# Low parts in halves, dense products moved into the packing time, and zero products, in an embedding-interaction tower

## The edit

Each low part is made by two operations, over the first and the second half of its chunks. The banks of the look-ups are swapped, so that the last couple goes to `look_ps`. The dense products of tile 0 go into the last look-up, behind its fifth chunk; those of the other tiles to the head of the tile's turn, behind all of its Gram products, and `layer3` of the tile before goes behind the turns of the next. Products of zeros stand ahead of the first look-up and in the last packing. `N1_DVE` goes from 3 to 2, so VectorE and ScalarE each save two of layer 1's four outputs. The last turn of tile 3 goes into layer 1 of tile 2. ScalarE makes the same four one-hot chunks as before; their row numbers, and how they are told, are written in another way. `ids_in` shares memory with `w2_sb`, and the load of the dense weights is issued earlier.

```diff
-N1_DVE = N1 - 1
+N1_DVE = N1 // 2
+
+WARM = [1, 1, 1, 2]
...
-            return look_ps if c % 2 == 0 else mlp_ps
+            return mlp_ps if c % 2 == 0 else look_ps
...
-            def dense(t, ns):
-                for n in ns:
+            def warm(n):
+                for _ in range(n):
+                    nc.tensor.matmul(turn_ps[:, 0, 0:2 * P], zeros[:, 0:P], zeros[:], start=True, stop=True)
+
+            def dense(t):
+                if t == 0:
+
+                    pe.wait_ge(look_saved, COUPLES - 1)
+                    pe.wait_ge(x_landed, 16)
+                    pe.wait_ge(wx_landed, 16)
+                for n in range(N1):
...
+                    if t == 0 and c == 2:
+                        pe.wait_ge(look_saved, COUPLES)
...
-                    if c == PAIR_CHUNKS - 1 and n >= N1_DVE - 1:
+                    if c == PAIR_CHUNKS - 1 and n % N1_DVE == N1_DVE - 1:
...
+            pe.wait_ge(zeros_ready, 1)
+            warm(WARM[0])
             pe.wait_ge(pick_ready, 1)
             pe.wait_ge(flat_ready, 1)
             widen(0)
+            warm(WARM[1])
             widen(1)
+            warm(WARM[2])
             look_up(0)
...
+            between[4] = [lambda: dense(0)]
             look_up(5, between)
-            pe.wait_ge(look_saved, COUPLES)
-            pe.wait_ge(x_landed, 16)
-            pe.wait_ge(wx_landed, 16)
...
-            dense(0, range(N1))
...
                 if t > 0:
-                    layer3(t - 1)
+                    dense(t)
                 if not last:
                     turn(t + 1, 2)
+                if t + 2 < TILES:
                     turn(t + 1, 3)
+                if t > 0:
+                    layer3(t - 1)
+                if last:
+                    warm(WARM[3])
                 turn_pairs(t)
...
+                elif t + 2 == TILES:
+
+                    layer1(t, sums[:6])
+                    turn(t + 1, 3)
+                    layer1(t, sums[6:8])
+                    pe.wait_ge(pairs_saved[2], t + 1)
+                    gram(t + 1, 0)
+                    layer1(t, sums[8:])
+                    gram(t + 1, 1)
+                    pe.wait_ge(y_saved, t)
+                    layer2(t, range(0, 2))
+                    gram(t + 1, 2)
+                    layer2(t, range(2, N1))
+                    gram(t + 1, 3)
...
-                    layer2(t, range(0, 3))
-                    if t + 2 < TILES:
-                        turn(t + 2, 0)
+                    layer2(t, range(0, 2))
+                    turn(t + 2, 0)
                     gram(t + 1, 2)
-                    layer2(t, range(3, N1))
-                    dense(t + 1, range(N1))
-                    if t + 2 < TILES:
-                        turn(t + 2, 1)
+                    layer2(t, range(2, N1))
+                    turn(t + 2, 1)
                     gram(t + 1, 3)
...
-                    nc.vector.tensor_tensor(low_of(i), table_of(i), high_of(i).bitcast(F32), ALU.subtract
-                                            ).then_inc(low_ready, 1)
+                    half = CHUNKS[c] // 2
+                    for ks in (slice(0, half), slice(half, CHUNKS[c])):
+                        ins = nc.vector.tensor_tensor(low_of(i)[:, ks, :], table_of(i)[:, ks, :],
+                                                      high_of(i)[:, ks, :].bitcast(F32), ALU.subtract)
+                    ins.then_inc(low_ready, 1)
...
+            nc.vector.memset(zeros[:], 0.0).then_inc(zeros_ready, 1)
...
-                nc.scalar.activation(h1[:, N1_DVE, :], mlp_ps[:, 1, h_cols[0]], ACT.Relu,
-                                     bias=b1_sb[:, N1_DVE:N1]).then_inc(h1_saved[1], 1)
+                for n in range(N1_DVE, N1):
+                    nc.scalar.activation(h1[:, n, :], mlp_ps[:, 1, h_cols[n % N1_DVE]], ACT.Relu,
+                                         bias=b1_sb[:, n:n + 1]).then_inc(h1_saved[1], 1)
```

More of the change, by code:

```diff
@@ L50 @@
 SPREAD = 2
-ACT_COUPLES = [1, 2, 3, 4]
+ACT_ROWS = {1: [7], 2: [7], 3: [9], 4: [9]}
 FIRST_GROUPS = [range(0, 4), range(4, 6)]
@@ L101, in by_act, with rows_made @@
 def by_act(c, k):
[L102 to L112, removed]
+    return k in ACT_ROWS.get(c, [])
+def rows_made(c, k, act):
+    return sum(by_act(a, b) == act for a in range(c + 1) for b in range(CHUNKS[a] if a < c else k + 1))
 def row_place(t, i):
@@ L134, in build @@
         ids_rows = sb("ids_rows", [P, NL + TILES * NG], I32)
-        row_ids_neg = sb("row_ids_neg", [P, 2])
-        ids_in = sb("ids_in", [2 * SPREAD, BATCH], I32)
+        row_ids_neg = sb("row_ids_neg", [P, 2, MAX_CHUNKS])
         ids_flat = sb("ids_flat", [2 * SPREAD, BATCH], F32R)
@@ L143, in build @@
         rows = sb("rows", [P, NL + HELD_TILES * NG, D])
+        zeros = sb("zeros", [P, 2 * P])
         known = sb("known", [P, KNOWN, BATCH])
@@ L154, in build @@
         y = sb("y", [1, BATCH])
+        ids_in = w2_sb[0:2 * SPREAD, 0:2, :].rearrange("p n m -> p (n m)").bitcast(I32)
         b1_sb = small_sb[:, 0:N1]
@@ L170, in build @@
         blank = sem("blank")
+        zeros_ready = sem("zeros_ready")
         consts_ready = sem("consts_ready")
@@ L240, in wide_dma @@
                 if c >= WIDE:
-                    sp.wait_ge(onehot_ready[0], dve_rows(c - WIDE, CHUNKS[c - WIDE] - 1))
-                    if c - WIDE in ACT_COUPLES:
-                        sp.wait_ge(onehot_ready[1], act_rows(c - WIDE))
+                    sp.wait_ge(onehot_ready[0], rows_made(c - WIDE, CHUNKS[c - WIDE] - 1, False))
+                    sp.wait_ge(onehot_ready[1], rows_made(c - WIDE, CHUNKS[c - WIDE] - 1, True))
                 n = FIELDS_OF[c] * BATCH
@@ L256, in _ @@
                     wide_dma(i // 2)
+                if i == 7:
+                    sp.dma_start(w1_sb[:, PAIR_CHUNKS, :], w1[:, PAIR_CHUNKS * H1:]).then_inc(wx_landed, 16)
             sp.dma_start(small_sb[:], small).then_inc(small_landed, 16)
-            sp.dma_start(w1_sb[:, PAIR_CHUNKS, :], w1[:, PAIR_CHUNKS * H1:]).then_inc(wx_landed, 16)
             sp.dma_start(w1_sb[:, 0:PAIR_CHUNKS, :].rearrange("p c n -> p (c n)"), w1[:, 0:PAIR_CHUNKS * H1]
@@ L277, in _ @@
             for i, n in enumerate((8, 10)):
-                nc.gpsimd.iota(row_ids_neg[:, i:i + 1], pattern=[[1, 1]], base=1 - n, channel_multiplier=-n,
+                nc.gpsimd.iota(row_ids_neg[:, i, 0:n], pattern=[[-1, n]], base=0, channel_multiplier=-n,
                                allow_small_or_imprecise_dtypes=True).then_inc(neg_ready, 1)
@@ L319, in row_made @@
                 if by_act(c, k):
-                    pe.wait_ge(onehot_ready[1], act_rows(c))
+                    pe.wait_ge(onehot_ready[1], rows_made(c, k, True))
                 else:
-                    pe.wait_ge(onehot_ready[0], dve_rows(c, k))
+                    pe.wait_ge(onehot_ready[0], rows_made(c, k, False))
             def look_up(c, between={}):
@@ L400, in layer2 @@
                 for n in ns:
[L401 to L404, removed]
+                    pe.wait_ge(h1_saved[n // N1_DVE], t * N1_DVE + n % N1_DVE + 1)
                     for m in range(N2):
@@ L538, in _ @@
             dve.wait_ge(ids_in_landed, 16)
-            copy(ids_flat[:], ids_in[:]).then_inc(flat_ready, 1)
+            copy(ids_flat[:], ids_in).then_inc(flat_ready, 1)
             dve.wait_ge(consts_ready, 3)
@@ L553, in _ @@
             copy = nc.scalar.copy
-            act.dma_start(ids_in[:], ids_onehot[0:2 * SPREAD * BATCH].rearrange("(n b) -> n b", b=BATCH)).then_inc(ids_in_landed, 16)
+            act.dma_start(ids_in, ids_onehot[0:2 * SPREAD * BATCH].rearrange("(n b) -> n b", b=BATCH)).then_inc(ids_in_landed, 16)
             table_dma(act, 1)
@@ L598, in save_y, with make_rows @@
                 copy(y[:, bass.ts(t, P)], look_ps[0:1, 0, P:2 * P]).then_inc(y_saved, 1)
-            def make_row(c):
-                k = CHUNKS[c] - 1
-                at = CHUNK0[c] + k
+            def make_rows(c):
                 if c < SPREAD:
-                    act.wait_ge(wide_ready, c + 1)
+                    act.wait_ge(wide_ready, SPREAD)
                 else:
                     act.wait_ge(wide_landed[c - SPREAD], 16)
[L608 to L614, removed]
+                n = samples(c).stop - samples(c).start
+                if c < COUPLES - 1:
+                    dist = gram_ps[:, :, samples(c)]
+                else:
+                    dist = dots[:].rearrange("p g q -> p (g q)")[:, 0:2 * n].rearrange("p (f b) -> p f b", f=2)
+                for k in ACT_ROWS[c]:
+                    at = CHUNK0[c] + k
+                    if rows_made(c, k, True) > 1:
+                        act.wait_ge(onehot_ready[1], rows_made(c, k, True) - 1)
+                    nc.scalar.activation(dist, wide_of(c), ACT.Abs,
+                                         bias=row_ids_neg[:, (CHUNKS[c] - 8) // 2, k:k + 1]).then_inc(dist_ready, 1)
+                    act.wait_ge(dist_ready, rows_made(c, k, True))
+                    if at >= RING:
```

(13 more changed lines are left out.)

## The program it belongs to

```python
e = jnp.stack([tbl_f[ids[:, f]] for f in range(26)], axis=1)      # 512 x 26 x 128
combined = jnp.concatenate([e, r_dense_x[:, None, :]], axis=1)    # 512 x 27 x 128
z = jnp.einsum('bfd,bgd->bfg', combined, combined)[:, TRIU_I, TRIU_J]
h = jnp.concatenate([z, r_dense_x], axis=1)                       # 512 x 479
h = jnp.maximum(h @ W_top1 + b_top1, 0.0)                         # 512
h = jnp.maximum(h @ W_top2 + b_top2, 0.0)                         # 256
y = h @ W_top3                                                    # 1
```

## Where the time went without the edit

| what | value |
|---|---|
| profiled execution, its own time | 111.49 us |
| its span | 109.7 us |
| PE, DVE, ACT, POOL busy | 97.6, 62.6, 54.3, 67.9 us |
| granted TensorE clock, all slices | 1.00 |
| low part of 128x1280, mean of 6 | 1484 ns |
| low part of 128x1024, mean of 6 | 1214 ns |
| DVE busy in 36 to 54 us | 17.74 of 18 us |
| PE busy in 36 to 54 us | 16.15 of 18 us |

### Profiler output for the unedited kernel

One profiled execution on the slowest core, in us unless ns is written; L12 is line 12 of the kernel. 1 busy time (PEld: TensorE's weight loads), 2 busy tenths in 40 slices (PEclk: granted clock), 3 DMA queues, 4 the chain that ended last, 5 costly groups with the idle time before them and its releaser, 6 DMA issues.

```text
span 109.7 us, 3454 instructions
## 1 busy us (share of the span) xinstructions
PE 97.6 (89%) x1526; PEld 82.4 (75%) x1526; DVE 62.6 (57%) x120; ACT 54.3 (50%) x69; POOL 67.9 (62%) x72
## 2 busy tenths in 40 slices
PE   0569999999998997996999789998999989996992
PEld 0226888888887995995888579986889858994970
DVE  2099899899889999999920340302602072306130
ACT  3489006767786395399352199324771162121112
POOL 3788787877777777778677776777767710000000
PEclk9999999999999999999999999999999999999999
DMA  2999998888887895121212211122111210000000
GB/s 43 326 408 389 372 402 273 285 277 241 319 267 259 215 395 191 48 60 39 57 48 61 69 49 51 54 58 66 54 49 54 60 42 0 6 6 6 0 0 1
DMA packets 5321, 15.35 MB, mean 140 GB/s; under 512 B 1749, under 2 KB 1749, under 8 KB 5306
## 3 DMA queue, kind: packets, MB, share of 16 engines
q1 hardware_dynamic: 3170, 10.53, 27.2%
q0 software_dynamic: 1984, 4.07, 12.7%
q10 hardware_dynamic: 152, 0.53, 1.4%
HBM read 15.12 MB, written 0.00 MB: 138 GB/s over the span
## 4 chain that ended last, share of the span: by engine, by line
PE 75%; DVE 13%; ACT 4%; DMA 4%; issue 1%; SPq 0%
PE mlp_ps L315 17%; PE look_ps L315 17%; PE mlp_ps L392 11%; PE gram_ps L378 9%; DVE low L497 8%; PE look_ps L406 8%; PE turn_ps L357 5%; DMA table<-tab_dram 4%; PE mlp_ps L366 4%; DVE onehot L484 3%; ACT high L565 2%; PE look_ps L414 2%; ACT vecs L588 1%; PE gram_ps L386 1%; DVE dots L505 1%
## 5 line engine op out<-in xcount | busy, mean ns | idle before, releaser
L282 POOL DMA_INDIRECT rows<-tbl_dram,ids_rows x62 | 66.9, 1078 | 19.5 <-issue 18.3
L484 DVE TENSOR_SCALAR onehot<-ids_wide,row_ids 128x768 fp32r<-128x768 int32 (+2 forms) x50 | 33.4, 710 | 5.3 <-ACT ids_wide L559 2.5
L315 PE MATMUL look_ps<-onehot,high 128*128 128x512 f32 (+1 forms) x52 | 16.2, 420 | 1.7 <-ACT high L565 0.8
L588 ACT COPY vecs<-turn_ps 128x512 f32<-128x512 f32 (+1 forms) x16 | 9.8, 619 | 14.2 <-PE turn_ps L357 14.2
L505 DVE STREAM_TRANSPOSE dots<-gram_ps 128x864 f32<-128x864 f32 x4 | 4.3, 1083 | 21.4 <-PE gram_ps L378 15.8
L315 PE MATMUL mlp_ps<-onehot,high 128*128 128x384 f32 (+1 forms) x56 | 15.0, 369 | 1.3 <-DVE onehot L484 1.3
L497 DVE TENSOR_TENSOR low<-table,high 128x1024 fp32r<-128x1024 f32 (+1 forms) x12 | 15.7, 1349 | 0.0
L315 PEld LDWEIGHTS look_ps<-onehot,high 128*128 128x128 f32 x52 | 10.3, 210 | 5.0 <-DVE onehot L484 3.1
L315 PE MATMUL mlp_ps<-onehot,low 128*128 128x384 f32 (+1 forms) x56 | 14.0, 353 | 0.0
L315 PE MATMUL look_ps<-onehot,low 128*128 128x512 f32 (+1 forms) x52 | 13.9, 376 | 0.0
L565 ACT CAST high<-table 128x1024 fp32r<-128x1024 f32 (+1 forms) x12 | 13.3, 1155 | 0.9 <-DMA table<-tab_dram 0.9
(11 more groups left out here) (40 smaller groups left out, 66.7 us busy)
## 6 DMA issues: line engine op xcount, KB each, us to landing
table<-tab_dram SPq DMA_DIRECT2D x6, 640.0 KB, 6.0
table<-tab_dram SPq DMA_DIRECT2D x5, 512.0 KB, 6.2
ids_wide<-ids_onehot_dram SPq DMA_DIRECT2D x4, 512.0 KB, 5.3
rows<-tbl_dram,ids_rows POOLq DMA_INDIRECT x62, 3.1
w_sb<-w_dram SPq DMA_DIRECT2D x1, 768.0 KB, 8.0
table<-tab_dram ACTq DMA_DIRECT2D x1, 512.0 KB, 5.1
w_sb<-w_dram SPq DMA_DIRECT2D x1, 512.0 KB, 9.1
known<-xt_dram SPq DMA_DIRECT2D x1, 256.0 KB, 8.0
```

The lines of the kernel that those rows point to most:

```text
L282: nc.gpsimd.indirect_dma_start(rows[:, place, :], None, tables[field], bass.IndirectOffsetOnAxis(ap=ids_rows[:, at:at + 1], axis=0)).then_ ...
L315: return nc.tensor.matmul(look_banks(c)[:, f, samples(c)], part(2 * c + f)[:, k, :], onehot[:, (CHUNK0[c] + k) % RING, f, samples(c)], sta ...
L484: nc.vector.tensor_scalar(onehot[:, at % RING, 0:FIELDS_OF[c], samples(c)], wide_of(c), row_ids[:, (CHUNKS[c] - 8) // 2, k:k + 1], None, A ...
L588: copy(vecs[:, t % 2, :, KNOWN + g.start:KNOWN + g.stop], spread(turn_ps[:, (NFIRST + u) % 2, :], len(g))).then_inc(turn_saved, 1)
```

## Measured

Slower: a run takes 0.6% more time than it did.

The changed kernel takes 112.25 us (median of 20 runs, 111.69 to 113.06), the kernel before, in 20 runs beside it, 111.69 us: a ratio of 1.006, with a 95% interval of 1.0035 to 1.0085. It is slower by 0.6%, where 108.5 us was forecast. The ratios with an interval leave out slow runs, those over 1.5% above the fastest of their kernel, while the medians in us are of all runs. The profiled executions have spans of 109.9 and 109.7 us.

A forecast was written before the change was run, and what follows sets the result against it. VectorE and TensorE were taken to hold each other up until about 62 us, then TensorE to run nearly without a break. 112.1 - 1.0 - 0.4 - 2.0 - 0.2 = 108.5 us, range 106.8 to 110.4.

The forecast's parts named there:

- The head, minus 1.0 us: Ahead of the look-ups: zero products give back some 2 us of TensorE, less the split low parts' cost; net minus 1.0 us.
- The price of the halves: In the look-ups: twelve more VectorE operations for the split low parts cost 0.7 to 1.6 us.
- Tile 0, minus 0.4 us: Dense moved into the last look-up no longer waits for the 0.81 us save but delays it; net minus 0.4 us.
- Tiles 1 and 2, minus 2.0 us: 0.89 us of dense fills TensorE's stand from 75.23 to 76.22 us behind ScalarE; minus 1.0 us each, 2.0 in all.
- The last tile, nothing: Dense, 0.89 us, moves into the packing; two zero products, about 0.45 us each, ahead of the pair transposes take it back.
- Layer 1's outputs two and two, minus 0.2 us: In layer 1: splitting its four output saves two and two lets VectorE start one product earlier, minus 0.2 us.
- The way to slower, 113.3 us: Halves cost the full 1.6 us, the head's faster clock only makes TensorE wait, dense delays ScalarE; 113.3 us, slower 0.04.

## Review

### Why the prediction was wrong

The prediction was 108.5 us; the change was made slower by 0.6% instead. The main cause is the end of the kernel: two zero products stood ahead of the last pair transposes, in the time in which VectorE packs the pairs, and cost 1.1%, about 1.2 us (without them the kernel took 111.05 us, 0.995 of before). Moving the dense products of the last tile into the same packing gave back less: with them put back as well the kernel took 111.77 us, 1.0018 of before. This last version has all the rest of the change, and so all the rest together moved the time by nothing that can be measured (0.9982 to 1.0054). The sum had 3.6 us for it: 1.0 at the head, 0.4 in tile 0, 2.0 in tiles 1 and 2, 0.2 for layer 1's saves.

- **The head, minus 1.0 us: wrong.** The step was that zero products would bring TensorE to speed sooner, for up to 2 us, less the price of halved low parts. Without the three zero products the ratio was 1.0034 (0.9994 to 1.0074) beside 1.006 with them: they buy nothing that can be measured. In six profiles the look-up products became fast at some moment between about 9.5 and 13 us behind the same zero products, at about 12 us in the kernel before, and at about 14 us in the one profile of the changed kernel without them. Where they were fast early, TensorE had to wait for VectorE's one-hot rows until about 10.5 us. The profile of the changed kernel did gain 0.58 us by the end of the first look-up, and lost it by the last couple, where VectorE, which sets the pace there, took 2.94 instead of 2.80 us for the low parts of each couple. With whole low parts that stretch took 34.44 us instead of 35.00.
- **The price of the halves: right in the trace, not found in the time.** The step was that twelve more operations of VectorE cost 0.7 to 1.6 us; 0.14 us a couple, 0.8 us for six, is the low end of it. With whole low parts the kernel took 112.34 us, a ratio of 1.0054 beside 1.006, and with the last zero products gone too 0.9961 beside 0.995: no gain, though one of up to some 0.5 us is not excluded. Near the end TensorE has a pause with nothing in the profile to wait for, 0.54 us in the changed kernel; in one trace with whole low parts the 0.52 us that remained of their gain was taken up by a longer pause. Whether that is so as a rule is open.
- **Tile 0, minus 0.4 us: mis-sized.** The dense products no longer wait 0.89 us for ScalarE's save of the looked-up rows, but they stand ahead of it with 0.89 us of their own, and it came 1.20 us later (63.73 instead of 62.53 us), and the first Gram products of tile 1, which wait for ScalarE behind it, began at 67.14 instead of 67.22 us. The prediction had named this delay, and the gain in the traces was under 0.1 us.
- **Tiles 1 and 2, minus 2.0 us: wrong, the largest miss.** The step was that TensorE stood still from 75.23 to 76.22 us because the chain of what ended last lay on ScalarE there. A chain shows what released the next piece, not that other engines are idle: TensorE was running the last Gram part, and its wait was 0.33 us. Even a full 0.99 us would have been filled by only 0.89 us of work, so 2.0 was above what the prediction's own rows allow. The moved dense products then took 1.09 us behind the Gram products instead of 0.89 us ahead. With those of tiles 1 and 2 put back, the kernel took 112.59 us, a ratio of 1.0088 instead of 1.006, so the move was worth about 0.3 us in all, not 2.0; by the traces the two tiles gained 0.31 us.
- **The last tile, nothing: mis-sized.** The forecast let 0.89 us of moved dense products and 0.9 us of zero products cancel. The zero products measured 1.2 us. The dense products, 0.89 us ahead of the Gram part, took 1.24 us behind it and had a pause of 0.54 us among them, so the move was worth 0.2 to 0.5 us in the traces and 0.7% in the times. Besides the 0.89 us of tile 0, here was the one long idle stretch of TensorE in the tiles (0.92 us for the packed pairs), and filling it with useful work paid; the zero products overfilled it.
- **Layer 1's outputs two and two, minus 0.2 us: right in the traces.** TensorE's wait for VectorE ahead of the last layer 2, 0.2 us before, is gone from the list of its waits, and layer 2 begins 2.94 us behind layer 1 instead of 3.10. No run tested it alone.
- **The way to slower, 113.3 us: wrongly added.** With 1.6 us for the halves and the other gains lost its terms give 113.7 us, or 113.5 with layer 1's 0.2 us kept.

What stays open is the pause, and with it where the time of the whole low parts went; no run took the pause away. Each version has one trace, so shares of 0.1 to 0.3 us in them are less sure than the times.

### What to carry to other kernels

Before work is moved into a gap, read the gap on the engine that is to do the work, in its own timeline or list of waits: a stretch of the chain that belongs to another engine may be full on this one. Fillers that compute nothing belong only where the engine is measured idle for longer than they take; in the packing of the last tile, layer 3 and four dense products already filled it. A gain early in a kernel counts only if it is still there at the next point where both traces can be compared, so follow a few such points to the end.

### What the runs showed of the hardware

TensorE paused for 0.4 to 1.0 us with nothing in the profile to wait for, in the profiles of the changed kernel and of all six experiments except one, where it was 0.11 us, and always at one place in its stream of instructions: counted in the trace, 2,951 weight loads and products lie ahead of it in all seven, so that it came twelve instructions further on in the program when the zero products at the head, twelve instructions, were left out. The queue that loads instructions shows, in the page of the changed kernel (packets, MB, share of the DMA engines):

```profile
q8 instruction: 12, 0.20, 0.7%
```

That is 12 packets of about 16 KB. The Trainium skill, "Runtime: NRT & Kernel Launch", section "Instruction fetch mechanics", says that instructions come in blocks of 16 KiB (256 instructions) while the block before is executed, at a cost that is mostly hidden. The packets' size agrees. In all seven traces the packet moved last ahead of the pause ended 1.25 to 1.50 us before TensorE went on (97.98 and 99.30 us in the changed kernel). In the trace with the longest pause, 1.02 us, that packet took 1.24 us; in the one without the last zero products alone, with a pause of 0.48 us, it took 0.93 us. That fits a wait for instructions, but that the pause is such a boundary is a guess that no run here tested.

TensorE's look-up products started 0.43 us apart at first and 0.23 us apart later, and the moment of the step differed by some 3 us between executions with the same work ahead of it, although TensorE had been busy with zero products and the spreading of the row numbers from 2.93 us on.
